# Gate matmuls that read their moving operand in runs of 16 columns, from two halves in turn, with large buffers on 128-byte boundaries

**Trace summary.** One profiled execution on the slowest core, in us unless ns is written; L12 is line 12 of the kernel. 1 busy time (PEld: TensorE's weight loads), 2 busy tenths in 40 slices (PEclk: granted clock), 3 DMA queues, 4 the chain that ended last, 5 costly groups with the idle time before them and its releaser, 6 DMA issues.

```text
span 1533.2 us, 21709 instructions
## 1 busy us (share of the span) xinstructions
PE 1516.1 (99%) x7328; PEld 1257.4 (82%) x7328; DVE 1199.6 (78%) x2163; ACT 842.8 (55%) x1354; POOL 61.1 (4%) x77
## 2 busy tenths in 40 slices
PE   8999999999999999999999999999999999999997
PEld 6888888888888888888888888888888888888886
DVE  6778878687786878868787787877878878778687
ACT  4555555555555555555555555555555555555554
POOL 0000000000000000000000000000000000000000
PEclk9999999999999999999999999999999999999999
DMA  4444544535344453544545344454544444444324
GB/s 159 104 91 102 127 106 107 122 86 135 97 115 118 96 137 82 124 109 102 130 96 125 98 107 121 105 128 99 120 106 106 117 107 112 114 105 123 83 56 111
DMA packets 520918, 168.18 MB, mean 110 GB/s; under 512 B 406592, under 2 KB 504000, under 8 KB 520896
## 3 DMA queue, kind: packets, MB, share of 16 engines
q1 hardware_dynamic: 520176, 166.33, 45.2%
q10 hardware_dynamic: 720, 1.58, 0.3%
HBM read 101.26 MB, written 66.58 MB: 109 GB/s over the span
## 4 chain that ended last, share of the span: by engine, by line
PE 98%; DVE 1%; issue 0%; DMA 0%; ACT 0%; POOL 0%; POOLq 0%; DVEq 0%; SPq 0%
PE ps_r L281 35%; PE ps_c L281 34%; PE ps_z L281 17%; PE ps_a L298 11%; DMA x_in<-x_tok 0%; DVE stats L639 0%; DVE cand L630 0%; DVE cand L627 0%; DVE h L633 0%; DVE cand L490 0%; DVE a L460 0%; DVE y L533 0%; DVE cand L496 0%; DVE stats L541 0%; DVE rh L460 0%
## 5 line engine op out<-in xcount | busy, mean ns | idle before, releaser
L490 DVE TENSOR_TENSOR cand<-cand,h 128x512 f32<-128x512 f32 x190 | 130.9, 689 | 252.2 <-ACT cand L376 252.2
L376 ACT ACTIVATE cand<-ps_c,gate_bias 128x512 f32<-128x512 f32 x190 | 131.0, 689 | 297.8 <-PE ps_c L281 297.8
L281 PE MATMUL ps_r<-a,w_parts 128*128 128x512 f32 (+1 forms) x1164 | 287.5, 396 | 0.5 <-DVE a L460 0.5
L281 PE MATMUL ps_r<-feat,u_parts 128*128 128x512 f32 x1152 | 287.4, 398 | 0.0
L281 PE MATMUL ps_z<-a,w_parts 128*128 128x512 f32 x1152 | 284.3, 395 | 0.0
L281 PE MATMUL ps_c<-a,w_parts 128*128 128x512 f32 (+1 forms) x1152 | 283.0, 394 | 0.6 <-issue 0.6
L281 PE MATMUL ps_c<-rh,u_parts 128*128 128x512 f32 (+1 forms) x1152 | 282.9, 394 | 0.0
L281 PEld LDWEIGHTS ps_r<-a,w_parts 128*128 128x128 f32 x1164 | 218.0, 188 | 53.1 <-DVE a L460 0.9
L281 PEld LDWEIGHTS ps_z<-a,w_parts 128*128 128x128 f32 x1152 | 216.2, 188 | 52.6
L281 PEld LDWEIGHTS ps_c<-a,w_parts 128*128 128x128 f32 x1152 | 215.5, 188 | 53.0 <-issue 1.0
L281 PEld LDWEIGHTS ps_c<-rh,u_parts 128*128 128x128 f32 x1152 | 215.4, 188 | 52.1 <-issue 0.2
(11 more groups left out here) (52 smaller groups left out, 1095.1 us busy)
## 6 DMA issues: line engine op xcount, KB each, us to landing
back<-turned SPq DMA_DIRECT2D x190, 256.0 KB, 2.6
tok<-back SPq DMA_DIRECT2D x512, 64.0 KB, 2.3
x_in<-x_tok SPq DMA_DIRECT2D x32, 512.0 KB, 3.9
h<-x_feat SPq DMA_DIRECT2D x31, 512.0 KB, 4.2
ytok<-back SPq DMA_DIRECT2D x248, 64.0 KB, 2.3
out<-y SPq DMA_DIRECT2D x31, 512.0 KB, 3.4
x_res<-x_tok SPq DMA_DIRECT2D x30, 512.0 KB, 4.7
raw_w<-w_t SPq DMA_DIRECT2D x2, 512.0 KB, 7.4
```

The costliest lines, as they stand in the source:

```text
L281: last = pe.matmul(ps[:, o, tokens], wt[name][:, w, c, o * P:(o + 1) * P], parts[:, d, c, tokens], start=begin and c == 0 and n == 0, stop ...
L376: nc.scalar.activation(cand[:, o, :], ps_c[:, o, :], ACT.Tanh, bias=gate_bias[:, 2, o:o + 1]).then_inc(tanh_done, 1)
L490: nc.vector.tensor_tensor(cand[:, c, :], cand[:, c, :], h_of(q[1])[:, c, :], ALU.subtract).then_inc(diff_done, 1)
```

**Starting point.**

| What | Value |
|---|---|
| Time, median of 3 (lowest to highest) | 1535.34 us (1535.05 to 1536.1) |
| The profiled execution: its own time, its span | 1535.0 us, 1533.2 us |
| TensorE matmul busy | 1516.1 us, 99% |
| TensorE weight load busy, mean of a gate's | 1257.4 us, 82%, 188 to 189 ns |
| VectorE busy | 1199.6 us, 78% |
| ScalarE busy | 842.8 us, 55% |
| DMA, mean rate | 110 GB/s |
| Mean granted TensorE clock | 0.998 of 2.4 GHz |

**Task.**

```python
for _ in range(3):
    a  = einsum('nm,bmd->bnd', adj, h)
    av = concatenate([a, a], axis=-1)
    z  = sigmoid(_lin(av, w3_w, w3_b) + _lin(h, u3_w, u3_b))
    r  = sigmoid(_lin(av, w4_w, w4_b) + _lin(h, u3_w, u3_b))
    hv = tanh(_lin(av, w5_w, w5_b) + _lin(r * h, u5_w, u5_b))
    h  = (1.0 - z) * h + z * hv
return _layernorm(x + h, axis=-1)
```

**Modification.** The access pattern of the gate matmuls gets one more level. Moving operand and output in PSUM are both seen as runs of 16 columns (64 bytes), and the runs are taken from the first and the second half of the tokens in turn: 0 to 15, 256 to 271, 16 to 31, 272 to 287, and so on. In the last slot's products of 256 tokens the same is done with halves of 128. Every column still meets the same weights and lands in the same place. The aggregation matmuls are as before. In SBUF, `ident` moves ahead of the weights and the small buffers (biases, constants, statistics) move behind all large ones, so that every large buffer begins on a 128-byte boundary.

```diff
--- before.py
+++ after.py
@@ -12,6 +12,7 @@
 T = 3
 GB = 4
 EPS = 1e-5
+LINE = 16
 
 
 def gated_graph_kernel(nc, x_tok, x_feat, adj_t, w3_t, w4_t, w5_t, u3_t, u5_t, biases, out):
@@ -38,19 +39,12 @@
             return ctx.enter_context(nc.semaphore(name))
 
 
+
         adj = sb("adj", [P, N])
+        ident = sb("ident", [P, P])
         raw = {n: sb(f"raw_{n}", [P, 2 * C, D]) for n in ("w3", "w4", "w5")}
         raw |= {n: sb(f"raw_{n}", [P, C, D]) for n in ("u3", "u5")}
         wt = {n: sb(f"{n}_parts", [P, 2, C, D], F32R) for n in ("u3", "w4", "w3", "w5", "u5")}
-        bias_in = sb("bias_in", [P, 5, C])
-        gate_bias = sb("gate_bias", [P, 3, C])
-        ident = sb("ident", [P, P])
-        zero = sb("zero", [P, 1])
-        table_first = sb("table_first", [P, 1])
-        minus_half = sb("minus_half", [P, GB])
-        eps = sb("eps", [P, GB])
-        minus_one = sb("minus_one", [P, GB])
-
 
 
         x_in = [sb(f"x_in{s}", [P, GB, D]) for s in range(STREAMS)]
@@ -64,10 +58,6 @@
         h = [sb(f"h{s}", [P, C, TOK]) for s in range(STREAMS)]
         feat = [sb(f"feat{s}", [P, 2, C, TOK], F32R) for s in range(STREAMS)]
         y = [sb(f"y{s}", [P, GB, D]) for s in range(STREAMS)]
-        stats = [sb(f"stats{s}", [P, GB, 6]) for s in range(STREAMS)]
-        mean_var = [sb(f"mean_var{s}", [P, GB, 2]) for s in range(STREAMS)]
-        rstd = [sb(f"rstd{s}", [P, GB]) for s in range(STREAMS)]
-        shift = sb("shift", [P, STREAMS, GB])
 
         a = sb("a", [P, 2, C, TOK], F32R)
         u = sb("u", [P, C, TOK])
@@ -75,6 +65,18 @@
         rh = sb("rh", [P, 2, C, TOK], F32R)
         z = sb("z", [P, C, TOK])
         cand = sb("cand", [P, C, TOK])
+
+        bias_in = sb("bias_in", [P, 5, C])
+        gate_bias = sb("gate_bias", [P, 3, C])
+        zero = sb("zero", [P, 1])
+        table_first = sb("table_first", [P, 1])
+        minus_half = sb("minus_half", [P, GB])
+        eps = sb("eps", [P, GB])
+        minus_one = sb("minus_one", [P, GB])
+        stats = [sb(f"stats{s}", [P, GB, 6]) for s in range(STREAMS)]
+        mean_var = [sb(f"mean_var{s}", [P, GB, 2]) for s in range(STREAMS)]
+        rstd = [sb(f"rstd{s}", [P, GB]) for s in range(STREAMS)]
+        shift = sb("shift", [P, STREAMS, GB])
 
         ps_a = ctx.enter_context(nc.psum_tensor("ps_a", [P, C, TOK], F32))
         ps_r = ctx.enter_context(nc.psum_tensor("ps_r", [P, C, TOK], F32))
@@ -274,12 +276,16 @@
 
         @block.tensor
         def _(pe):
+            def in_turn(columns):
+
+                return columns.rearrange("p (j n e) -> p n j e", j=2, e=LINE)
+
             def gate(ps, o, name, parts, begin, end, tokens=slice(0, TOK)):
                 last = None
                 for c in range(C):
                     for n, (w, d) in enumerate(PASSES):
-                        last = pe.matmul(ps[:, o, tokens], wt[name][:, w, c, o * P:(o + 1) * P],
-                                         parts[:, d, c, tokens],
+                        last = pe.matmul(in_turn(ps[:, o, tokens]), wt[name][:, w, c, o * P:(o + 1) * P],
+                                         in_turn(parts[:, d, c, tokens]),
                                          start=begin and c == 0 and n == 0,
                                          stop=end and c == C - 1 and n == len(PASSES) - 1,
                                          skip_group_check=True)
```

**After the run.** Slower: a run takes 2.7% more time than it did.

With the change the kernel takes 1577.21 us, against 1535.44 us before, measured together: a ratio of 1.0271, with a 95% interval of 1.0254 to 1.0289. It is 42 us slower.

What follows compares the result with a forecast made beforehand. TensorE's matmul pace was taken to bound the kernel: 13.3 ns saved per matmul, times 5760 = 77 us, buffer shift nothing, so 1535.3 - 77 = 1458.5 us. Predicted 1459 us, range 1452 to 1545 us.

Steps and rivals of the forecast that it cites:

- What sets the time: TensorE sets the kernel's end: 98% of the chain, 86% of the span in gate matmuls, so only their pace counts.
- the spare cycles: Gate matmuls: the extra cycle per 16 columns, from following one line with its neighbour, disappears: 13.3 ns per matmul, 77 us.
- Where the spare cycle was put: In TensorE's own reading, at each 64 bytes: one extra cycle per 16 columns, plus some 16 cycles fixed per matmul.
- The neat fraction: Gate matmuls: 256 more columns cost 113.3 ns, 272 cycles and not 256, so one extra cycle for every 16 columns.
- the pace the same from gate to gate: TensorE's gate matmuls: same pace in every gate, 233 ns for each 512-column matmul, whatever the other engines are doing.
- The shift of the buffers: SBUF layout: moving where the buffers begin, taken alone, was put at nothing.
- The rival: Gate matmuls: each jump to another place costs TensorE one more cycle, 32 per matmul, kernel 1612 us; chance of slower 0.20.

**Why the prediction was wrong.**

The prediction was 1459 us, faster, in a range of 1452 to 1545 us; the kernel took 1577.21 us, 42 us more than before.

**What sets the time: right.** It said that TensorE's matmul pace alone sets the end, so that only the pace counts. The chain is 98% TensorE before and after, waits stayed at 11 us in all, and 0.45 us more for the five gates of a slot, by 96 slots, is about the whole loss.

**The main cause: the moving operand is read in turn.** With the buffers on boundaries and everything straight the kernel takes 1502.68 us; with the moving operand alone read in runs of 16 columns from the two halves in turn it takes 1576.48 us, and with the output alone written so, 1502.97 us. The reading in turn puts a 512-column matmul from 227 to 240 ns, 13 ns by 5760 matmuls = 75 us. Over the kernel before, whose matmuls took 233 ns on average, it is 7 ns and 42 us. The step that failed is the one that took the spare cycle as the price of following one line (64 bytes) with its neighbour, and so expected 77 us back from jumping. No spare cycle went away; jumping in runs of 16 columns added 32 more to the straight read's 32.

**Where the spare cycle was put: wrong.** From 233 ns for 512 columns and 120 ns for 256 the prediction made one spare cycle for every 16 columns and 16 fixed ones. On boundaries, straight matmuls of 256, 320 and 512 columns take 120, 146 and 227 ns, each about 32 cycles over its columns, so that from 256 to 512 columns 107 ns are added, 256 cycles and no spare one. Those of 384 columns took 171 to 185 ns and fit neither rule. The 233 ns was itself a mean of 231, 232 and 237 ns, with a buffer off its boundary. The neat fraction was an accident of that mean. Nor was the pace the same from gate to gate, as the prediction had it: in the gate that reads `feat` it settled at 227 ns.

**The shift of the buffers: wrong.** It was put at nothing, with no reason given. Alone it makes the kernel 32 us faster (1502.68 against 1534.93 us): the gates that read `a` and `rh`, which by the sizes of the buffers had begun 96 bytes past a 128-byte boundary, went from 233 to 227 ns. The clue stood in the trace before: `feat`, which already began on a boundary, was read at 227 ns from its sixth matmul on. A mean over a gate hides it. In this order, -32 us from the boundaries and +74 us from the reading in turn make the measured +42 us. In the other order the reading in turn costs 42 us (1576.61 us with the buffers left where they were), and the shift then gives nothing.

**The rival: its direction right, its rule wrong.** The sentence for the other side had one more cycle for each jump, 77 us on top of the kernel before, and 1612 us. A matmul of 512 columns did take 32 cycles more than a straight one on boundaries, one for each jump, and that came to 74 us on top of 1503 us. That it is so near to 77 us is luck, for the price does not go by the jump: with another pattern in each gate, runs of 64 columns from the same two halves cost nothing, and runs of 8 took 243 ns, where one cycle for each jump makes 253 ns.

The Trainium skill, "SBUF — State Buffer", section "Door 1: The DMA port swizzle", speaks of 16-byte lines in SBUF and lets fp32 be read at full rate with a step of up to 4 elements. A run of 16 columns is four whole such lines, so by that rule the pattern meets no more lines than the straight read and would cost no more. Here it costs 13 ns, and of the runs tried only those of 64 columns were free; the measurement decides.

**What stays open.** Why reading short runs from places in turn costs is not settled. Halving the weights (1553.79 us, gates in turn still 240 ns) and shifting them (1576.56 us) left the read in turn as it was, so its price goes neither with the width nor with the place of the weights. Nor does any run show why a straight read is slower off a boundary.

**What to carry to other kernels.**

Where TensorE's matmul pace is the whole time, put both operands of fp32r matmuls on 128-byte boundaries, the weights as well as the moving operand, and read the moving operand straight. The boundaries were worth 32 us of 1535 us here, with no instruction changed. Tried were a moving operand 96 bytes past a boundary and weights 32, 64 and 96 bytes past one. If it has to be read in pieces, long ones are the safer choice: runs of 64 columns from two halves cost nothing, in the one gate that had them. Look at the intervals between single matmuls before working with their mean, and measure a third width before splitting a cost into a fixed part and one for each column. When a change has two parts, price each by itself: here one gained 2.1%, and the other, put on top of it, lost more than twice that. Price them in both orders too, as the first was worth nothing once the second was in.

**What the runs showed that was not expected.**

The place of the weights changes the pace of a matmul whose moving operand is untouched: with weights 32, 64 or 96 bytes past a boundary the straight gates went from 227 to 233 ns, and the kernel from 1502.68 to 1533.66 us, while a weight load kept its 188 ns. The Trainium skill, "SBUF — State Buffer", section "Who interferes with whom", calls TensorE's two read ports, for the moving operand and for the weights, independent. Here the loads kept their time, but the pace of the straight read depends on both addresses. Whether the two reads meet in the memory, or the weights' place acts in another way, was not tried.

Read in turn in runs of 16 from two halves, matmuls of 256, 384 and 512 columns take 120, 180 and 240 ns: 288, 432 and 576 cycles, nine for every eight columns. At 256 columns that is no more than the straight read's 120 ns, which is why the last slot's products did not show the cost.

The straight pace carries something over from the matmuls before it. With boundaries alone, `feat`'s gate goes through 233 and 231 ns before it settles at 227 ns. In the kernel with half of the weights in some gates (1553.79 us), behind a w4 gate that was read in turn, the straight w3 gate needed ten matmuls (232, 229, 233, 236, 224, 231, 236, 228, 232, 231 ns) before it did.

The Trainium skill, "TensorE: Matmul & The Clock Gate", section "Wait — 56ns, not 53.3ns?", gives starts of successive matmuls as the columns at 2.4 GHz plus some 2.5 ns, measured as 215.7 ns for 512. No gate matmul here held that pace; the best steady one was 227 ns, at a granted clock of 0.997. And none of 128 or 192 columns came steadily below about 112 ns, with 128x128 fp32r weights loaded for each.
